# One fused two-layer kernel on eight cores: a GpSimd subtraction moved ahead of a product, copies and a mean written as two-operand VectorE operations, a square root moved ahead, and a normalising shared by two engines

### What is the reference?

```python
xn = _layernorm(x)                                  # layer 0
x = x + attn0(xn) + ffn0(xn)
#  attn0: q, k, v = linear(xn); qw = exp(linear(q) * s); qw /= cumsum(qw); pq = cumsum(qw * q)
#         mk = pq * k; kw = exp(linear(mk) * s); kw /= cumsum(kw); pk = cumsum(kw * mk); pk * v
#  ffn0:  weights lut[idx] (688 hidden features): down(silu(gate(xn)) * up(xn))
xn = _layernorm(x)                                  # layer 1
x = x + attn1(xn) + ffn1(xn)
#  attn1: softmax attention, 16 heads of 16, then a projection
#  ffn1:  8 experts of 176 features, 2 kept per token by group-limited top-k, and a shared one of 352
```

### Which lines change?

Five edits, in the order of the diff. (1) The mean of a layer norm, half of a sum, is computed as sum * -0.5 + sum with a two-operand operation in the place of a multiplication by a scalar. (2) GpSimd takes the low part of hidden chunk 7 ahead of the third product of the second scan, in the place of behind it. (3) VectorE makes the product of the last hidden chunk ahead of the statistics of the first half of the tokens, in the place of behind them. (4) At the start of layer 1, ScalarE takes the square root of the second half's variances ahead of the wait for the bias rows and the first high part, in the place of behind it; of the four normalisings of that half, ScalarE keeps two, now ahead of the second high part, and VectorE does two, ahead of its first low part; the high part of the first expert weights goes behind the high parts of the turned tokens. (5) The three casts of the routing weights become max(w * 1, w) with a two-operand operation.

```diff
@@ -68,7 +68,7 @@
         dve.tensor_tensor(work[:, 1, tokens], mean_e, mean_o, ALU.subtract).then_inc(done, 1)
         dve.tensor_tensor(work[:, 2, tokens], stats[:, tokens, 2], stats[:, tokens, 5], ALU.add).then_inc(done, 1)
         dve.wait_ge(done, 1)
-        dve.tensor_scalar(mean[:, tokens], work[:, 0, tokens], 0.5, None, ALU.mult).then_inc(done, 1)
+        dve.scalar_tensor_tensor(mean[:, tokens], work[:, 0, tokens], -0.5, work[:, 0, tokens], ALU.mult, ALU.add).then_inc(done, 1)
         dve.wait_ge(done, 2)
         dve.scalar_tensor_tensor(work[:, 3, tokens], work[:, 1, tokens], 0.25, work[:, 1, tokens], ALU.mult, ALU.mult).then_inc(done, 1)
         dve.wait_ge(done, 5)
@@ -466,8 +466,9 @@
         hidden_low(6)
         times(1, 2)
         times(1, 3)
+        hidden_low(7)
         weighted(1, 2)
-        for g in range(7, 2 * C0):
+        for g in range(8, 2 * C0):
             hidden_low(g)
             if g >= 2 * C0 - 4 and g < 2 * C0 - 1:
                 n = g - 2 * C0 + 4
@@ -1076,8 +1077,8 @@
         dve.wait_ge(x_ffn, TT // 2)
         add_to_x(0, (2, 3), x1_ok)
         dve.wait_ge(x1_ok, TT // 2)
+        product(11)
         statistics(0, rows_ok)
-        product(11)
         dve.wait_ge(rows_ok, TT)
         next_stats_of(dve)
         half = slice(0, TT)
@@ -1838,19 +1839,19 @@
 
         for k in range(KD):
             turned_high(FIRST, k)
+        act.wait_ge(*last_stats_kept)
+        act.activation(small[:], var[:, TT:NT], ACT.Sqrt, bias=eps_col[:]).then_inc(root, 1)
         wait(act, rows_in, 3 * 16)
         high_part(0)
-        act.wait_ge(*last_stats_kept)
-        act.activation(small[:], var[:, TT:NT], ACT.Sqrt, bias=eps_col[:]).then_inc(root, 1)
-        high_part(1)
         wait(act, stat_step, 11)
-        for j in range(TT, NT):
+        for j in range(TT, TT + TT // 2):
             act.activation(x_tok[:, j - TT, :], x_sb[:, j, :], ACT.Identity, scale=rstd[:, j:j + 1],
                            bias=shift[:, j:j + 1]).then_inc(normed, 1)
+        high_part(1)
         act.activation(rt_hi[:], rt[:], ACT.Copy).then_inc(hi_ok, 1)
-        gate_up_high(0)
         for k in range(KD):
             turned_high(SECOND, k)
+        gate_up_high(0)
         gate_up_high(1)
         act.activation(ident_b[:], ident[:], ACT.Copy).then_inc(ident_ok, 1)
 
@@ -2007,10 +2008,10 @@
             for r in range(PART):
                 part = w_parts[:, :, r * LANE:r * LANE + NX]
                 if r < PART - 1:
-                    chain(dve.tensor_copy(part, w_rest[:]))
+                    chain(dve.scalar_tensor_tensor(part, w_rest[:], 1.0, w_rest[:], ALU.mult, ALU.max))
                     chain(dve.tensor_tensor(w_rest[:], w_rest[:], part, ALU.subtract))
                 else:
-                    dve.tensor_copy(part, w_rest[:]).then_inc(w_ready, 1)
+                    dve.scalar_tensor_tensor(part, w_rest[:], 1.0, w_rest[:], ALU.mult, ALU.max).then_inc(w_ready, 1)
 
         def whole_maxima(h):
             halves = half_max[:, h % 2, :].rearrange("p (n k) -> p n k", k=2)
@@ -2066,14 +2067,18 @@
         rows_of_second(range(TT, NT))
         dve.wait_ge(rows_ok, NT)
         last_stats_of(dve)
-        wait(dve, rows_in, 3 * 16)
-        low_part(0)
         half = slice(TT, NT)
         dve.wait_ge(root, 5)
         dve.reciprocal(rstd[:, half], small[:]).then_inc(stat_step, 1)
         dve.wait_ge(stat_step, 10)
         dve.scalar_tensor_tensor(shift[:, half], mean[:, half], -1.0, rstd[:, half], ALU.mult,
                                  ALU.mult).then_inc(stat_step, 1)
+        dve.wait_ge(stat_step, 11)
+        for j in range(TT + TT // 2, NT):
+            dve.scalar_tensor_tensor(x_tok[:, j - TT, :], x_sb[:, j, :], rstd[:, j:j + 1],
+                                     shift[:, j:j + 1].broadcast_to([P, D]), ALU.mult, ALU.add).then_inc(normed, 1)
+        wait(dve, rows_in, 3 * 16)
+        low_part(0)
         low_part(1)
         values(FIRST, 0)
         for k in range(KD):
```

### Where does the old version spend its time?

The page is one execution under the profiler, slowest core; times in us unless marked ns, Lnnn a source line. Parts: engine busy times, 40 slices in busy tenths (PEclk is TensorE's granted clock), DMA queues, the critical chain, the costliest instruction groups (busy, mean ns, idle before and its releaser), DMA issues.

```text
span 355.1 us, 5500 instructions; the slowest of 8 cores (348.2 to 355.1 us)
## 1 busy us (share of the span) xinstructions
PE 313.1 (88%) x1995; PEld 207.3 (58%) x1995; DVE 259.8 (73%) x407; ACT 186.0 (52%) x335; POOL 131.7 (37%) x120
## 2 busy tenths in 40 slices
PE   1967997896797979966999699999999999999995
PEld 0325664575576858965987578877774343333333
DVE  1998778899969497864828877777759999993013
ACT  3588665230374413325725433343258878877991
POOL 6000000798354283652986858655420000000000
PEclk9998899999999898998869999999999999999999
DMA  5954610196000000018528999200000000000001
GB/s 99 252 120 138 203 55 2 34 268 196 0 2 0 0 1 3 0 18 221 203 90 158 136 139 144 48 2 0 0 6 0 6 0 0 5 1 4 0 2 59
DMA packets 18756, 23.19 MB, mean 65 GB/s; under 512 B 3738, under 2 KB 14586, under 8 KB 18730
## 3 DMA queue, kind: packets, MB, share of 16 engines
q1 hardware_dynamic: 18730, 22.84, 28.4%
HBM read 18.46 MB, written 4.28 MB: 64 GB/s over the span
## 4 chain that ended last, share of the span: by engine, by line
PE 43%; DVE 6%; ACT 3%; DMA 2%; issue 2%; SPq 0%; DVEq 0%; ACTq 0%
PE ps L1646 9%; PE ps L1624 8%; PE ps L53 3%; PE ps L54 3%; PE ps L55 3%; PE ps L1543 3%; PE ps L1635 3%; DMA region<-in_b_o 2%; PE ps L1588 2%; PE ps L1592 2%; PE ps L1590 2%; ACT parts L1823 1%; DVE x_sb L2056 1%; DVE half_max L1935 1%; PE ps L1603 1%
## 5 line engine op out<-in xcount | busy, mean ns | idle before, releaser
L1823 ACT ACTIVATE parts<-ps 128x512 f32<-128x512 f32 x128 | 65.8, 608 | 11.6 <-PE ps L1624 11.3
L2025 DVE TENSOR_REDUCE half_max<-ps 128x1 f32<-128x512 f32 x86 | 53.1, 683 | 3.0 <-PE ps L1635 2.5
L1935 DVE TENSOR_REDUCE half_max<-ps 128x1 f32<-128x512 f32 x42 | 28.9, 689 | 15.5 <-PE ps L1543 15.5
L439 POOL TENSOR_TENSOR stage<-stage 128x512 f32<-128x512 f32 x8 | 14.0, 1758 | 61.3 <-DVE stage L887 61.3
L1646 PE MATMUL ps<-parts,v_sb 128*32 128x512 f32 x256 | 34.1, 604 | 0.4 <-ACT parts L1823 0.4
L491 PE MATMUL ps<-mask,table 128*32 128x464 bf16 (+2 forms) x432 | 27.7, 403 | 6.2 <-DVE mask L825 6.1
L825 DVE TENSOR_SCALAR mask<-region,entry 128x1856 bf16<-128x1856 bf16 (+2 forms) x36 | 26.6, 783 | 0.8 <-PE ps L491 0.5
L898 DVE RECIPROCAL stage<-stage 128x512 f32<-128x512 f32 x8 | 26.7, 3342 | 0.0
L1438 POOL TENSOR_TENSOR hid_parts<-qkv,hid_parts 128x512 fp32r<-128x512 f32 (+2 forms) x14 | 19.0, 1354 | 14.8 <-ACT hid_parts L1816 14.8
L53 PE MATMUL ps<-xt_hi,gu_hi 128*128 128x512 f32 (+2 forms) x56 | 24.3, 434 | 0.0
L432 POOL TENSOR_TENSOR hid_lo<-hid,hid_hi 116x512 fp32r<-116x512 f32 (+1 forms) x12 | 16.4, 1363 | 20.4 <-ACT hid_hi L737 20.4
(11 more groups left out here) (261 smaller groups left out, 824.8 us busy)
## 6 DMA issues: line engine op xcount, KB each, us to landing
k_stack<-k_parts SPq DMA_DIRECT2D x24, 128.0 KB, 9.5
k_parts<-parts SPq DMA_DIRECT2D x4, 512.0 KB, 5.8
region<-in_gate_w SPq DMA_DIRECT2D x2, 704.0 KB, 8.0
region<-in_up_w SPq DMA_DIRECT2D x2, 704.0 KB, 7.4
dn<-in_down_w SPq DMA_DIRECT2D x1, 1408.0 KB, 10.2
x_sb<-in_x SPq DMA_DIRECT2D x2, 512.0 KB, 7.8
q_parts<-parts SPq DMA_DIRECT2D x2, 512.0 KB, 3.1
region<-idx_rows SPq DMA_DIRECT2D x1, 976.0 KB, 7.7
```

Source lines behind the costliest of these rows:

```text
L1823: act.activation(prob_slot(t, j), ps[:, score_bank(HG * t + j), :], ACT.Exp, scale=1.0 / HD ** 0.5).then_inc(exp_ok, 1)
L1935: dve.tensor_reduce(half_max[:, u // HU, c:c + 1], misc, AX.X, ALU.max, negate=True).then_inc(first_reduced, 1)
L2025: dve.tensor_reduce(half_max[:, g % 2, c:c + 1], ps[:, bank_of("reduce", g * HU + u), :], AX.X, ALU.max, negate=True).then_inc(reduced, 1)
```

### What were the times without the change?

| | us |
|---|---|
| time, median of 3 runs (lowest to highest) | 353.85 (353.14 to 354.2) |
| time of the profiled execution | 356.86 |
| span of its slowest core (all cores 348.2 to 355.1) | 355.1 |
| TensorE busy in that span | 313.1 (88%) |
| VectorE busy | 259.8 (73%) |
| ScalarE busy | 186.0 (52%) |
| GpSimd busy | 131.7 (37%) |

### What was expected?

The prediction took TensorE's standing still for other engines in three places as the limit: 3.3 + 2.2 + 0.7 = 6.2 us off, or 347.7 us, range 344.3 to 351.3.

### Did it help?

Change in run time: -0.61%.

The changed kernel took 351.71 us (median of 7 runs, 350.87 to 352.77) against 354.09 for the kernel before, beside it. The ratio is 0.9939, with a 95% interval of 0.9921 to 0.9958: about 2.2 us faster, where 6.2 were forecast. One of the seven runs of the kernel before was in a slower state (369.1 us), and the ratio leaves it out. The time is outside the stated range of 344.3 to 351.3 us.

What follows compares the result with a forecast made beforehand.

Steps and rivals of the forecast that it cites:

- the tail, forecast at 3.3 us: Layer 0's tail: low part moved into GpSimd's wait, last product ahead of statistics; 1.88 + 1.41, about 3.3 us.
- The first term: Layer 0's tail: TensorE gets its 2.27 us wait back; VectorE's product at 142.14, which waited 1.88 us, passes most on.
- The second term: Layer 0's tail: the last product no longer stands behind 1.41 us of statistics, which delay the last down chunk.
- The start of layer 1, forecast at 2.2 us: Root and half the normalising leave the path to TensorE's transposes, ready at 164.9: 2.2 of 2.91 us idle.
- The routing weights (the new casts), forecast at 0.7 us: Routing: casts of 0.80 and 0.60 us become 0.19 us operations; about 1.0 us removed, 0.7 counted for GpSimd stalls.
- The strongest way to the other side: VectorE's normalisings and two-operand forms collide with GpSimd, delaying low parts and values for TensorE; near 356 us; slower 0.05.

### Why was the prediction right in direction and wrong in size?

**Main cause of what was measured.** The gain of about 2.2 us (ratio 0.9939) is that of the reordered start of layer 1: with that edit alone the kernel took 352.44 us against 354.68, ratio 0.9929 (0.9906 to 0.9953). TensorE's wait for the normalised second half fell from 3.11 to 1.30 us (mean of the cores), and the stretch from the start of layer 1 to the router's maximum from 22.50 to 20.30 us. The reordered tail of layer 0, which was to bring the largest part, brought nothing that could be measured: alone it gave 0.9997 (0.996 to 1.0034).

**The step that failed: the tail, forecast at 3.3 us.** It summed two terms: 1.88 us, for which VectorE's product of hidden chunk 10 waited for TensorE in the kernel before and by which it was to come earlier, and 1.41 us for the last product's place ahead of the statistics.

- The first term took these 1.88 us for TensorE's wait of 2.27 us passed on. They were mostly TensorE's clock. Behind that wait the slowest core of the kernel before was granted 0.60 and 0.55 of the full clock from 134 to 138 us, and the clock fell on all its other cores too. Two of the runs leave the tail as it was (the start of layer 1 alone, the casts alone); on 4 of their 16 cores the clock stayed full behind the same wait of 2.27 us. There the product waited 0.34 us and came 1.5 us earlier, and the tail took 28.6 us where it took 30.1 on the cores whose clock fell. One of the four, core 4 of the kernel with the start of layer 1 alone (in the first line the granted clock is the third number from the end):

```profile
134.00:138.00 4.00, 4.00 (x19) 3.15 (x18) 4.00 (x5) 0.31 (x1) 1.47 (x2) 1.00 0.00 0
...
136.35 2.45 DVE L909 TENSOR_TENSOR_SCAN stage<-one,stage 128x512 f32<-128x512 f32 x2
139.15 0.69 DVE L879 TENSOR_TENSOR hid<-hid,ps 116x512 f32<-116x512 f32 x1 [0.34 <-PE ps L55]
```

- So the new order by itself took nothing off the tail: at the full clock it took 28.9 us, on five cores of the changed kernel and on all eight of the kernel with the tail's edits alone. The 2.27 us of TensorE ahead of a down chunk did go. But TensorE's transposes, soon after, wait for the product of chunk 10, and this stands behind two scans on VectorE, which works without a gap up to it. Beside two GpSimd subtractions the scans now took 3.42 us in the place of 2.45. The product came 0.97 us earlier than in the kernel before, whose clock had fallen, and 0.55 us later than in the old order at the full clock, and TensorE stood 2.53 us for it on every core. With the product put ahead of the scans in the changed kernel this wait was gone, the tail fell from 29.63 to 26.28 us and the kernel took 348.13 us, ratio 0.98 (0.9748 to 0.9853). At the full clock on both sides the tail fell by 2.6 us, from 28.9. So there was room, in another order of VectorE's queue.
- The second term was worth nothing, and the kernel before already shows it. Its statistics ended at 148.03 (146.62 and 1.41 us), and TensorE's last matmul for the last product at 148.01, so the product had no earlier start to gain; on all eight cores the two ends lie within 0.02 us. On its slowest core:

```profile
147.62 0.39 PE L55 MATMUL ps<-xt_lo,f_hi 128*108 128x512 f32 x1
...
148.12 0.69 DVE L879 TENSOR_TENSOR hid<-hid,ps 108x512 f32<-108x512 f32 x1
```

In the changed kernel the last product, now ahead of the statistics, waits 2.72 us for TensorE on the slowest core and 1.59 on core 0. From the last product to the start of layer 1 the cores take 7.43 us, where it was 7.47.
- The forecast did not count the clock, and yet its 1.88 us held it. With the old tail the clock fell behind the wait of 2.27 us on 20 of 24 cores (the kernel before and the two runs that leave the tail as it was), at 1.5 us each. With the new tail it fell behind the wait of 2.53 us on 3 of 16 (the changed kernel and the tail alone): in the changed kernel to 0.50 from 142 to 146 us on core 4, and the tail took 30.5, 31.7 and 30.5 us on these three. With the product ahead of the scans it fell on none of eight. Why the later wait cost the clock less often stays open. The means of the tail, 30.13 us before and 29.63 after, differ by no more than those of kernels with the same tail (29.55 to 30.13). The metric is the slowest core, so the gain in the mean span (3.4 us between the two profiled executions) is not the gain in time. The Trainium skill, in "TensorE: Matmul & The Clock Gate", section "What's actually happening", says that the gate's activity window is free-running and is not reset with the kernel. That agrees with the same wait of 2.53 us costing the clock on cores 1, 4 and 6 and not on the five others.

**The start of layer 1, forecast at 2.2 us: held.** ScalarE's half of the normalising still followed the rows and the first high part, as predicted. From the start of that high part to TensorE's transposes all eight cores took 1.81 us, where it was 4.11 or 4.12 on seven of them before, so 2.3 us went. That the transposes of the slowest core began at 164.81, and 164.9 was forecast, is partly luck: its layer 1 began 1.2 us later than that of the slowest core before, and the rows came 1.3 us sooner behind it. The stretch fell by 2.20 us in the mean. On cores with the full clock throughout it fell from 21.2 us (cores 1, 3 and 5 before) to 19.6 (cores 0, 1, 4, 5 and 7 after), by 1.6; the rest of the mean is on cores that lost their clock. Four cores of the kernel before had a lower clock at some point from 164 to 172 us, behind the long wait; in the changed kernel two had.

**The routing weights (the new casts), forecast at 0.7 us: held in its own stretch, in part by another edit.** From the first weights to the turned ones the cores take 2.93 us in the place of 3.62. The reordered start alone, with the old casts, already has 3.28; the new casts took off 0.35 us beside it and 1.02 without it. The ranking ahead of them, from the sum of the scores to the first weights, took 7.27 us in the place of 6.93. That goes with the reordered start, not with the casts: in the three kernels that have it the ranking took 7.27 to 7.68 us, in the three others 6.73 to 6.93. In the slowest core of the changed kernel the ranking meets GpSimd:

```profile
184.13 1.28 POOL L1426 TENSOR_TENSOR gu_lo<-region,gu_hi 128x512 fp32r<-128x512 f32 x1
184.24 1.22 DVE L2000 TENSOR_TENSOR kept_score<-score,g_rank 128x32 f32<-128x32 f32 x1
```

An operation that took 0.19 us in the kernel before took 1.22, because it began just after a GpSimd subtraction and ended with it. Alone the new casts gave 0.9964 (0.9933 to 0.9995). The gains of the parts, run one by one, add up to more than the whole; their intervals are wide, and how much of the difference is overlap stays open.

**The mean in another form** entered no term of the sum, and no run has it alone. At the start of layer 1 its old form took 1.34 us beside a GpSimd memset and the new one took 0.15; but on all eight cores of the changed kernel ScalarE, done with the root, then waited 0.73 to 2.96 us for the rows from memory, so most of this lay off the path. Where GpSimd ran subtractions, in the tail, a wait of 1.24 to 1.31 us only fell on a neighbouring two-operand operation.

**The strongest way to the other side**, VectorE's added work and collisions with GpSimd making TensorE wait longer than it gained, did happen in the tail, by scans stretched by 0.97 us, but not at the place named and not by enough to turn the sign.

### What carries over to other kernels?

Before an engine's wait for TensorE is counted as room, look at the clock that TensorE was granted in the work it waits for: of 1.88 us here, 1.5 were there only on cores whose clock had fallen. When an edit takes a wait away from an engine, follow that engine's queue to the next thing that it waits for, and read in the code what that is; a releaser that the trace does not name yet, because it was early before, can hold the engine for as long. An engine that is busy without a gap ahead of that point (VectorE here, with reciprocals and scans) limits what the edit can give until its own queue is reordered: moving one product ahead of two scans took the ratio from 0.9939 to 0.98, more than the whole change had given. Where the metric is the slowest of several cores, count what a wait of two to three microseconds does to the clock behind it on some cores, as well as the wait itself.

### What did the runs show of the hardware?

Which of GpSimd's operations a small VectorE operation waits for depends on its operands. In the kernel before, casts of 128x32 elements (one operand in SBUF) took 0.80 and 0.60 us, the first beside a GpSimd memset, the second beside a subtraction. With two operands such operations took 0.19 us beside memsets, but 0.71 and 1.19 to 1.22 beside GpSimd subtractions of 0.73 and 1.26 to 1.28 us, with which they ended. The Trainium skill, in "SBUF — State Buffer", section "Who interferes with whom", states this: copies, casts and scalar forms can take the port pair shared with GpSimd, and a form with two inputs in SBUF contends with a GpSimd instruction that reads SBUF but not with one that only writes it. The traces agree: at the start of layer 1 the mean took 1.34 us as a scalar form beside a memset and, in the changed kernel, 0.15 as a two-operand form beside the same memset of that kernel. Here, then, replacing a cast by a two-operand form helped where GpSimd wrote constants, and not where it subtracted. The slowest cores before and after:

```profile
159.76 1.34 DVE L71 TENSOR_SCALAR mean<-stat_work 128x4 f32<-128x4 f32 x1
...
160.97 0.15 DVE L71 SCALAR_TENSOR_TENSOR mean<-stat_work 128x4 f32<-128x4 f32 x1
```

Long operations were stretched on both sides: two scans of 128x512 took 3.42 us in the place of 2.45 beside two GpSimd subtractions, which took 2.11 and 2.20 us where others of their kind on that core took 1.30.

A wait of TensorE of 2.27 us was followed by a granted clock of 0.50, so 1.2 GHz, on 20 of 24 cores, and one of 2.53 us, some 8 us later in the kernel, on 3 of 16.
